# Feed-forward in staggered token halves, one-hot biases, tile-wise fp4 levels and late rotations in a two-layer attention kernel

### Which function is being tuned?

```python
x = x + L0_xattn(ctx, layernorm(x), mask, ...)
x = x + L0_ffn(layernorm(x), ...)
x = x + L1_xattn(layernorm(x), ctx, ctx, ...)   # rotary queries and keys, two key sets (a, t)
x = x + L1_ffn(layernorm(x), ...)               # rows and weights through fp4_quant_dequant

# L0_ffn: three blocks, each
y = layernorm(h @ w_up.T + b_up) * gamma + beta   # w: dequantized 4-bit plus lora_b @ lora_a
h = h + gelu(y) @ w_down.T + b_down

# fp4_quant_dequant, over blocks of 16
scale = max(max|x| / 6, 1e-12)
q = nearest_on_fp4_grid(x / scale) * scale
```

### What was edited?

- The feed-forward runs in six half-stages: half 1 is one block behind half 0, so that block 1 of half 0 goes beside block 0 of half 1. Half 0 starts while the first attention's last rows are still being finished.
- The transposed rows of a half are put into an accumulation bank by a product with the identity that stays open, and each block's down product adds to it; the identity product of `h` per block goes. The down biases are summed ahead, since the open sum never gets them.
- The up bias and the value bias come from a bf16 one-hot product of the bias vectors, each split into three bf16 parts.
- The fp4 levels of the weights are made in parts during the tiles of the first attention, in buffers of their own, and their transposes go to the start of the feed-forward.
- The rotations are ordered half by half; those of the second half (numbers 4 to 7) finish in the first two tiles of the second attention. Filler products ahead of that attention go.
- The value products and their copies (now ScalarE instead of VectorE) move beside the first half-stage. Hardware loops over tiles of the first attention on VectorE, ScalarE and GpSimd are written out.

```diff
-        bc = sb("bc", [P, 10, P])
-        BC_B1, BC_LNOW, BC_LNOB, BC_BVA, BC_BO, BC_BFFN = 0, 3, 4, 5, 7, 8
+        bc = sb("bc", [P, 6, P])
+        BC_LNOW, BC_LNOB, BC_BVA, BC_BO, BC_BFFN = 0, 1, 2, 4, 5
+        bias_parts = sb("bias_parts", [3 * 32, P], BF16)
+        bias_rest = sb("bias_rest", [3 * 32, P])
+        bias_row = sb("bias_row", [P, 5])
+        bias_hot = sb("bias_hot", [P, 5, P], BF16)
...
-        ROTATIONS = ((KA, 0), (KA, 1), (KT, 0), (KT, 1), (QA, 0), (QT, 0), (QA, 1), (QT, 1))
-        rope_banks = lambda n: (0, 1) if n < 3 else (4 + 2 * (n % 2), 5 + 2 * (n % 2))
-        PAIR_BANK = (0, 0, 1, 0)
+        ROTATIONS = ((KA, 0), (KT, 0), (QA, 0), (QT, 0), (KA, 1), (KT, 1), (QA, 1), (QT, 1))
+        ROPE_BANKS = ((0, 1), (0, 1), (4, 6), (0, 1), (6, 7), (6, 7), (7, 7), (7, 7))
+        STEPS = ((0, 0), (1, 0), (0, 1), (2, 0), (1, 1), (2, 1))
+        STATS = {(0, 0): 3, (1, 0): 4, (0, 1): 5, (2, 0): 6, (1, 1): 7, (3, 0): 8, (2, 1): 9, (3, 1): 10}
+        def step(blk, g):
+            return STEPS.index((blk, g)) + 1
...
+            for t in range(1, B - 1):
+                attend0(t, t % 2, True, True)
+                if t == 3:
+                    magnitudes(1, NWG)
+            exponentials0(B - 1, 0, maskcol[:, B - 1:B])
+            exponentials0(B - 1, 1, 0.0)
+            outT0(B - 2)
+            act.wait_ge(ctxT_ps, 1)
+            for g in range(2):
+                last = nc.scalar.activation(ctxT[:, g * 512:(g + 1) * 512], R[g][:, :], ACT.Copy)
+            last.then_inc(ctxT_rdy, 1)
+            save_y(B - 2)
+            def save_hT(g):
+                act.wait_ge(rowsT_ps, g + 1)
+                nc.scalar.activation(hT[:, g * 512:(g + 1) * 512], banks[6 + g], ACT.Copy).then_inc(rowsT, 1)
...
+            save_hT(0)
             outT0(B - 1)
+            save_w4T(0)
+            save_w4T(1)
             save_y(B - 1)
...
+            def narrow_q1(n):
+                w, g = ROTATIONS[n]
+                m = (QA, QT).index(w)
+                act.wait_ge(rope_sum, n + 1)
+                src = rope_t[n][0].rearrange("p (b n) -> p b n", n=P)
+                for e in range(2):
+                    last = nc.scalar.activation(qT1_bf[m][:, 4 * g:4 * g + 4, e, :], src, ACT.Copy,
+                                                scale=parity[:, e:e + 1])
+                last.then_inc(q_narrow, 1)
+            def gelus(blk, g):
+                act.wait_ge(upT_ps, step(blk, g))
+                nc.scalar.activation(gT[g], banks[4 + g], ACT.Gelu, bias=vcol[:, R_BETA + blk:R_BETA + blk + 1],
+                                     scale=vcol[:, R_GAMMA + blk:R_GAMMA + blk + 1]).then_inc(gelu, 1)
+            def save_h(blk, g):
+                act.wait_ge(down_ps, step(blk, g))
+                nc.scalar.activation(hT[:, g * 512:(g + 1) * 512], banks[6 + g], ACT.Identity,
+                                     bias=vcol[:, R_BIAS + 2 * blk + 1:R_BIAS + 2 * blk + 2]).then_inc(h_ready, 1)
+            def save_x2(g):
                 act.wait_ge(rows_ready, g + 1)
                 nc.scalar.activation(x_rows[:, 4 * g:4 * g + 4, :].rearrange("p t d -> p (t d)"), banks[2 + g],
                                      ACT.Copy).then_inc(x2_ready, 1)
-            for n in range(3, 6):
-                upper(n)
+            def save_x3T(g):
+                act.wait_ge(rowsT_ps, 3 + g)
+                nc.scalar.activation(x3T[:, g * 512:(g + 1) * 512], banks[(0, 5)[g]], ACT.Copy).then_inc(rowsT, 1)
+            act.wait_ge(w4T_ps, 3)
+            for c, width in enumerate(CW):
+                last = nc.scalar.activation(wdT[0:width, c, :], banks[4][0:width, c * P:(c + 1) * P], ACT.Copy)
+            last.then_inc(w4T_rdy, 1)
+            act.wait_ge(v1_ones, 1)
+            for k in range(4):
+                act.wait_ge(v1_ps, k + 1)
+                nc.scalar.activation(v1[:, 2 * k:2 * k + 2, :, :, 0:DH1].rearrange("p b c h n -> p (b c) h n"),
+                                     banks[k % 2].rearrange("p (c h d) -> p c h d", c=4, d=DH1), ACT.Copy)\
+                    .then_inc(v1_rdy, 1)
+            gelus(0, 0)
+            save_h(0, 0)
+            save_hT(1)
+            for blk in range(1, 3):
+                gelus(blk, 0)
+                gelus(blk - 1, 1)
+                save_h(blk, 0)
+                save_h(blk - 1, 1)
+            upper(0)
+            upper(1)
+            save_x2(0)
+            save_x3T(0)
+            gelus(2, 1)
+            save_h(2, 1)
+            narrow_q1(2)
+            narrow_q1(3)
+            upper(2)
+            upper(3)
+            save_x2(1)
+            save_x3T(1)
...
+            attend1(0)
+            upper(4)
+            upper(5)
+            attend1(1)
             upper(6)
-            attend1(0)
             upper(7)
-            for t in range(1, B):
...
+            def w4_part(t):
+                if t == 0:
+                    dve.wait_ge(ld["fp4"], 16 * 5)
+                    amax(w4, NWG)
+                elif t == 1:
+                    inverse_scales(NWG, sc4[0])
+                elif t == 2:
+                    ratios(w4, NWG).then_inc(ratio_ready, 1)
+                elif t == 4:
+                    magnified(1, NWG)
+                elif t == 5:
+                    rounded(NWG).then_inc(w4_levels, 1)
...
+            def bias_operands():
+                part = lambda v, k: v[32 * k:32 * k + NVEC, :]
+                link(nc.vector.tensor_copy(part(bias_parts, 0), vec_rows[:, :]))
+                link(nc.vector.tensor_tensor(part(bias_rest, 1), vec_rows[:, :], part(bias_parts, 0), ALU.subtract))
+                link(nc.vector.tensor_copy(part(bias_parts, 1), part(bias_rest, 1)))
+                link(nc.vector.tensor_tensor(part(bias_rest, 2), part(bias_rest, 1), part(bias_parts, 1), ALU.subtract))
+                nc.vector.tensor_copy(part(bias_parts, 2), part(bias_rest, 2))
...
+                link(nc.vector.tensor_copy(bias_hot[:, :, :], bias_row[:, :].unsqueeze(2).broadcast_to([P, 5, P])))
+                nc.vector.tensor_tensor(vcol[:, R_BIAS + 5:R_BIAS + 6], vcol[:, R_BIAS + 3:R_BIAS + 4],
+                                        vcol[:, R_BIAS + 5:R_BIAS + 6], ALU.add).then_inc(bias_ready, 1)
...
+            def rotation_straight(n):
                 w, g = ROTATIONS[n]
...
+                if n < 6:
+                    dve.wait_ge(rope_ps, n + 1)
+                else:
+                    dve.wait_ge(rope_half, n - 5)
+                    dve.wait_ge(rope_hi, n - 3)
+                return nc.vector.scalar_tensor_tensor(
+                    out=as4(rope_t[n][0]), in0=as4(banks[ROPE_BANKS[n][0]]), scalar=vcol[:, R_BQA + w:R_BQA + w + 1],
+                    in1=along(rope[:, 2 if w in (KA, KT) else 0, :], 4), op0=ALU.add, op1=ALU.mult)
+            def rotation_turned(n):
+                w, g = ROTATIONS[n]
                 dve.wait_ge(rope_ps, n + 1)
...
+                link(nc.vector.scalar_tensor_tensor(
+                    out=as4(rope_t[n][1]), in0=as4(banks[ROPE_BANKS[n][1]]), scalar=rbcol[:, w:w + 1],
+                    in1=along(rope[:, 3 if w in (KA, KT) else 1, :], 4), op0=ALU.add, op1=ALU.mult))
+            def rotation_added(n):
+                w, g = ROTATIONS[n]
+                t0, t1 = rope_t[n]
                 whole = kT1[(KA, KT).index(w)][:, g * 512:(g + 1) * 512] if w in (KA, KT) else t0
                 nc.vector.tensor_tensor(whole, t0, t1, ALU.add).then_inc(rope_sum, 1)
...
+            def rotation(n):
+                rotation_straight(n)
+                rotation_turned(n)
+                rotation_added(n)
+            ffn_rows = lambda g: banks[2 + g].rearrange("p (t d) -> p t d", d=D)
+            def up_moments(blk, g):
+                dve.wait_ge(up_ps, step(blk, g))
+                moments(ffn_rows(g), 8 + 4 * g, 4)
+            def up_normalized(blk, g):
+                if blk:
+                    dve.wait_ge(upT_ps, step(blk - 1, g))
+                normalized(STATS[blk, g], yn[g].rearrange("p (t d) -> p t d", d=D), ffn_rows(g), 8 + 4 * g, 4)\
+                    .then_inc(up_norm, 1)
+            def row_moments(g):
                 dve.wait_ge(hrows_ps, g + 1)
...
+                moments(ffn_rows(g), 8 + 4 * g, 4)
+            def rows_normalized(g):
+                normalized(STATS[3, g], rows_n[:, 4 * g:4 * g + 4, :], ffn_rows(g), 8 + 4 * g, 4).then_inc(rows_ready, 1)
+            up_moments(0, 0)
+            rows_before(B - 1, 1)
+            up_normalized(0, 0)
+            rows_after(B - 1, 1)
+            x_rows_normed(B - 1, 1)
+            for blk in range(1, 3):
+                up_moments(blk, 0)
+                up_moments(blk - 1, 1)
+                up_normalized(blk, 0)
+                up_normalized(blk - 1, 1)
+                rotation(blk - 1)
+            row_moments(0)
+            up_moments(2, 1)
+            rows_normalized(0)
+            up_normalized(2, 1)
+            rotation(2)
             rotation(3)
```

(264 more changed lines are left out.)

233 lines of the change are left out of this document (76 added, 157 removed).

### What does the profiler show before the change?

How to read it: one execution, slowest core, us unless ns; L and a number is a source line. 1 busy time by engine, 2 the same in 40 slices (tenths; PEclk the granted TensorE clock), 3 DMA queues, 4 the chain that set the end, 5 groups by cost and what they waited for, 6 DMA issues and landing times.

```text
span 302.6 us, 5692 instructions
## 1 busy us (share of the span) xinstructions
PE 261.4 (86%) x1990; PEld 170.9 (56%) x1994; DVE 224.7 (74%) x588; ACT 135.6 (45%) x247; POOL 109.4 (36%) x87
## 2 busy tenths in 40 slices
PE   0699999989999999997789999696988874879785
PEld 0244445668888887897655456333655542536553
DVE  1869999745767766778786976888679965687894
ACT  1298778255245325514234233564555544442321
POOL 5229999994343241113331221070102121221110
PEclk9999999999999999999999999999799999797999
DMA  7930000000000002000000000000000000000001
GB/s 214 257 109 0 1 2 0 0 2 0 3 2 0 2 0 74 3 1 3 0 0 0 2 1 0 0 2 0 2 2 2 3 0 2 1 0 0 18 20 36
DMA packets 9684, 5.80 MB, mean 19 GB/s; under 512 B 2197, under 2 KB 9145, under 8 KB 9657
## 3 DMA queue, kind: packets, MB, share of 16 engines
q1 hardware_dynamic: 9296, 5.36, 6.2%
q10 hardware_dynamic: 361, 0.09, 0.2%
HBM read 4.92 MB, written 0.52 MB: 18 GB/s over the span
## 4 chain that ended last, share of the span: by engine, by line
PE 64%; DVE 18%; issue 7%; ACT 5%; DMA 2%; POOL 1%; ACTq 1%; DVEq 0%
PE outs L1599 10%; PE scores L1582 4%; PE ring L1540 4%; DVE negmax L1222 3%; PE scores L1919 3%; DMA gate<-in_gating 2%; PE outs L1613 2%; PE scores L1716 2%; PE ring L1560 2%; PE scores L1488 2%; PE ring L1901 2%; PE scores L1686 2%; PE scores L1490 2%; PE outs L1724 2%; PE outs L1745 2%
## 5 line engine op out<-in xcount | busy, mean ns | idle before, releaser
L385 POOL TENSOR_TENSOR rn<-ssq,mhalf 128x24 f32 (+1 forms) x8 | 33.1, 4174 | 5.6 <-DVE ssq L909 5.6
L1599 PE MATMUL outs<-big,pe_room 128*128 128x96 f32 x256 | 32.8, 280 | 0.8 <-ACT pe_room L616 0.6
L1599 PEld LDWEIGHTS outs<-big,pe_room 128*128 128x128 f32 x256 | 30.3, 191 | 4.2 <-ACT pe_room L616 2.3
L958 DVE TENSOR_REDUCE negmax<-ring 128x4 bf16<-128x1024 f32 x16 | 19.6, 1224 | 13.2 <-PE ring L1564 13.2
L391 POOL TENSOR_TENSOR qkn<-big,rn 128x1536 f32<-128x1536 f32 x8 | 22.0, 2761 | 4.7 <-DVE pe_room L948 4.5
L740 ACT ACTIVATE pe_room<-scores 128x1024 f32<-128x1024 f32 x16 | 15.5, 1021 | 15.6 <-PE scores L1817 15.6
L1222 DVE TENSOR_REDUCE negmax<-ring 128x4 bf16<-128x1024 f32 x16 | 19.5, 1221 | 3.7 <-PE ring L1794 3.7
L906 DVE COPY big<-scores 128x512 f32<-128x512 f32 (+1 forms) x24 | 16.4, 683 | 4.3 <-ACT pe_room L549 4.2
L456 POOL TENSOR_TENSOR rstd<-vpe,mhalf 128x4 f32<-128x4 f32 x8 | 8.1, 1008 | 28.7 <-DVE vpe L988 28.7
L1582 PEld LDWEIGHTS scores<-big 64*128 64x128 f32 x256 | 16.9, 189 | 0.4
L1582 PE MATMUL scores<-big 64*128 64x128 f32 x256 | 16.9, 272 | 0.0
(11 more groups left out here) (275 smaller groups left out, 651.1 us busy)
## 6 DMA issues: line engine op xcount, KB each, us to landing
c_rows<-in_ctx SPq DMA_DIRECT2D x1, 512.0 KB, 4.8
x_rows<-in_x SPq DMA_DIRECT2D x1, 512.0 KB, 6.1
wkv_s<-in_wkv SPq DMA_DIRECT2D x1, 512.0 KB, 6.7
qkn<-in_w SPq DMA_DIRECT2D x1, 512.0 KB, 8.5
out_rows<-x_rows SPq DMA_DIRECT2D x8, 64.0 KB, 1.6
cst<-in_consts SPq DMA_DIRECT2D x1, 454.0 KB, 9.1
qw_i<-in_qweights SPq DMA_DIRECT2D x1, 384.0 KB, 8.3
bc<-in_vecs SPq DMA_DIRECT2D x1, 384.0 KB, 3.8
```

The costliest lines, as they stand in the source:

```text
L385: nc.gpsimd.tensor_tensor(rn[:, t, :], ssq[:, t, :], mhalf[:, :], ALU.pow).then_inc(normed, 1)
L958: nc.vector.tensor_reduce(negmax0[par][:, :].rearrange("p (e k) -> p e k", e=2)[:, :, 2 * g:2 * g + 2], ring[:, :].rearrange("p (e k n) -> ...
L1599: last = mm(O[h // 4][:, (h % 4) * VN:(h % 4 + 1) * VN], probs[half][:, e * PAIRS + pair, :], v0[:, t, half, h * V0:h * V0 + VN], start=(h ...
```

### How fast was the old version?

| what | us |
|---|---|
| time, median of 3 (lowest, highest) | 304.65 (304.06, 305.45) |
| profiled execution, its own time | 304.53 |
| span of the profile | 302.6 |
| TensorE matmul busy | 261.4 (86%) |
| VectorE busy | 224.7 (74%) |
| ScalarE busy | 135.6 (45%) |
| GpSimd busy | 109.4 (36%) |
| mean granted TensorE clock, share of full | 0.983 |

### What did the forecast say?

The prediction took the kernel to be bound, where the change acts, by TensorE and close behind it VectorE. It summed 304.65 - 11.5 - 8.4 + 5.5 + 1 to about 291 us, 8 times in 10 between 285.5 and 297.

### Faster or slower?

Change in run time: +2.6%.

The kernel became slower. Four runs took 310.76 to 316.24 us, median 315.47, against a median of 304.94 before; the ratio is 1.0263, with an interval of 1.0137 to 1.0389. The ratio leaves out the two longest of the four runs, in which the mean granted clock was lowest (0.935); the other two had 0.940 at 314.98 us and 0.960 at 310.76 us, and their median is 312.87.

A forecast was written before the change was run, and what follows sets the result against it.

The forecast's parts named there:

- I allow 1 for a lower granted clock: Whole kernel: with the filler products gone and TensorE thinner, a lower granted clock was to add 1 us.
- From 184.63 to the first shifted scores at 212.02 another 27.4 us: From the feed-forward's row sum to the second attention's first shifted scores: 27.4 us was to become 19, minus 8.4.
- A paired stage at 9 us: Feed-forward: each paired stage takes 9 us; two stay exposed, so 29.5 us becomes 18, minus 11.5.
- they still start near 155: Paired stages keep their start near 155 us, the first half-stage sliding under the first attention's last output tiles.
- The late rotations: First two tiles of the second attention: about 8 us VectorE and 5 TensorE, partly in idle time, plus 5.5 us.
- four serial stages and late rotations at a fallen clock: Strongest slower case, 307 us: four serial half-stages of some 10 us, late rotations and fallen clock exposed; any slowdown 0.03.

### Why was the prediction wrong?

**The main cause is TensorE's clock.** The change takes TensorE off its dense stretch (busy 30.00 of 30 us in the feed-forward before, 21.06 of 30 after, from 155 to 185 us), so TensorE waits for VectorE more often, and some 27 us between 164 and 224 us are granted only 1.2 GHz (stretches of 3 us, each counted by how far its granted clock lies below full). With nothing added but 59 filler products, whose results are not read, in TensorE's waits, and the waits that place them, the clock stayed at 2.4 GHz there and the kernel took 304.68 us instead of 315.47; between the two profiles the span fell by 9.9 us, from 313.2 to 303.3, of the 10.6 by which it had risen. Most of that, 6.75 us, lies in the first two tiles of the second attention, where the change had put the late rotations' products in sequence with VectorE's passes: at half clock a product of 512 columns took up to 2.1 us, at full clock about 1.1 in the same kind of row, and the two tiles took 22.57 against 15.82 us. Before the change they took 9.28. The changed kernel's own four executions say the same: with a mean granted clock of 0.960 it took 310.76 us, with 0.935 up to 316.24.

The Trainium skill, "TensorE: Matmul & The Clock Gate", section "What's actually happening", says that the clock is held down by default and that activity releases it. By that rule the trace agrees: the clock fell to half at 200 us after 6 us with TensorE busy 2.72 us.

**"I allow 1 for a lower granted clock" was the step that failed most.** The prediction saw that the 26 filler products ahead of the second attention went and that TensorE became thinner, and priced it at 1 us; it cost 9.9 us. It did not ask which products would lie on the chain while the clock was down. How much depends on that is argued here, and only in part shown: the kernel before, with its 26 fillers taken out, had its clock at 0.70 from 210 to 220 us, and its first two tiles, which hold no rotation products, took 1.6 us longer. Its time did not move (304.67 us), but its fillers had stood on the chain, some 1.6 us of it, and other stretches differed too.

**"From 184.63 to the first shifted scores at 212.02 another 27.4 us" was misread.** This is the tail, from the sum of the feed-forward's rows to tile 0 of the second attention. The chain of waits passes through the shifted scores of tile 1 at 212; those of tile 0 started at 207.18, off that chain. The tail was 22.63 us, so 4.8 of the 8.4 us that were to come from it were a tile counted as tail. It became 23.28 us, and 21.77 with the fillers: a gain of 0.9 at full clock, where 19 us were forecast. VectorE still has both halves' moments and normalizations, two rotations, the start of a third and the maxima in it.

**"A paired stage at 9 us" was right, "they still start near 155" was not.** Two paired stages, each a block of one half beside a block of the other, were to take 18 us where three blocks had taken 29.5. With the fillers they took 9.28 and 9.38 us (158.45, 167.73, 177.11), and without them 10.81, with a fallen clock, and 9.25. But they start 3.5 us later than the three blocks did. Two things are seen there in the traces, and no experiment tested them: the transposes of the context (1.04 us) now stand in the first attention's last tile, whose last mixing began 1.6 us later (140.93 against 139.31); and before the first down product ScalarE loads a table for 1.28 us, and TensorE waits 1.91 us for it and the GELU. So 29.58 us became 18.66 at full clock, 10.9 less as forecast (11.5), of which the later start took 3.5.

**The late rotations were sized about right at full clock.** The forecast was 5.5 us for them; the first two tiles took 6.5 more than before with the clock held, 13.3 without. With the late rotations moved back ahead of the attention the kernel still took 312.42 us without fillers (312.87 and 315.47 are the changed kernel's medians of two and of four), and with fillers it was 1.7 us longer (306.35 against 304.68).

**The sum at full clock:** 3.5 (later start) - 10.9 (paired stages) - 0.9 (tail) + 6.5 (tiles 0 and 1) + 1.1 (tiles 2 and 3) + 1.4 (the rest) = 0.7 us of span. So even with the clock held the order gives nothing that can be measured (ratio 0.9977, 0.9938 to 1.0015). The forecast was a gain of 13.4 us and the span rose by 10.6; of these 24 us the clock makes 8.9, the tail 7.5, the later start 3.5, the tiles and the rest behind them 3.5, and the paired stages 0.6. The way to be slower that the prediction named, four serial stages and late rotations at a fallen clock, 307 us, had the second half right; the stages were not the loss. Why tile 2 takes 5.56 us instead of 4.48 after the rotations was not tried.

### What carries over to other kernels?

A dense TensorE stretch is worth its clock as well as its products: when a change thins it, look for the large products that then lie on the chain, and price them at half clock. If products must wait for VectorE one after another, put cheap filler products into the waits ahead of them and compare; here 59 of them were worth 9.9 us between two profiles. Fillers that stand on the chain cost time of their own: without its 26 the kernel before was 1.6 us shorter between its rotation products and the first tile. Before a stage is measured by a row of the chain of waits, check in the timeline that the row is the first of its kind.

### What did the runs show of the hardware that was not expected?

- TensorE's busy share alone does not tell its clock. The changed kernel had it busy 8.71 of 10 us from 210 to 220 us and was granted half throughout; the kernel with fillers had it busy 7.52 us between the same times at full clock. At half clock the same products fill about twice the time (up to 2.1 us against 1.1).
- The clock of the same kernel differs between executions: the kernel before took 302.85 us at a mean granted clock of 0.989 and 308.74 at 0.966, within 25 executions. Its copy without the fillers had the clock down already from 143 to 149 us (0.71 and 0.73), where the two kernels are the same.
- The unchanged last part, from tile 4 of the second attention on, took 74.75 us in the kernel before without its fillers, where the clock stayed full, 76.34 in the kernel before (0.96) and 77.8 in the changed one (0.93), with fillers or without. So some 3 us of the end hang on such dips; whether the change upstream moves them, or they differ by execution, is not shown.
